# Row sums of six head groups turned on VectorE and spread through DRAM; two FFN products on GpSimd; one weight operation moved

**Trace summary.** How to read it: one execution, slowest core, us unless ns; L and a number is a source line. 1 busy time by engine, 2 the same in 40 slices (tenths; PEclk the granted TensorE clock), 3 DMA queues, 4 the chain that set the end, 5 groups by cost and what they waited for, 6 DMA issues and landing times. The chain is left out here.

```text
span 313.8 us, 6323 instructions; the slowest of 8 cores (311.2 to 313.8 us)
## 1 busy us (share of the span) xinstructions
PE 277.2 (88%) x2273; PEld 189.7 (60%) x2273; DVE 201.4 (64%) x543; ACT 193.4 (62%) x429; POOL 67.6 (22%) x77
## 2 busy tenths in 40 slices
PE   3965869699989999999999998989888898999976
PEld 1621347574665666666676766747766766566755
DVE  3384473338876858585754532886579779877674
ACT  4331893437798877969698864420534558888631
POOL 6000000006563434426160110002001105300000
PEclk9995559789999999999999999999999999999999
DMA  7999999900974929396757999980020000000000
GB/s 175 326 321 365 333 339 300 305 2 18 182 152 93 163 75 230 133 235 138 197 157 231 289 352 335 336 314 4 10 80 0 2 0 0 3 0 3 2 1 17
DMA packets 15525, 48.78 MB, mean 155 GB/s; under 512 B 2214, under 2 KB 5606, under 8 KB 11526
## 3 DMA queue, kind: packets, MB, share of 16 engines
q1 hardware_dynamic: 15302, 48.26, 52.5%
q10 hardware_dynamic: 192, 0.12, 0.2%
HBM read 37.23 MB, written 0.13 MB: 119 GB/s over the span
## 5 line engine op out<-in xcount | busy, mean ns | idle before, releaser
L1242 ACT ACTIVATE scr<-SS,nmax 128x512 f32<-128x512 f32 (+1 forms) x96 | 65.9, 687 | 6.9 <-DVE nmax L1376 6.5
L1376 DVE CUSTOM_DVE_ANT_0 SS<-PS,W 128x512 f32<-128x512 f32 x64 | 43.3, 685 | 27.6 <-PE PS L1035 25.0
L1082 PE MATMUL PS<-ident,scr 128*128 128x128 f32 x352 | 55.4, 277 | 0.8 <-ACT PT L992 0.4
L1082 PEld LDWEIGHTS PS<-ident,scr 128*128 128x128 f32 x352 | 41.0, 140 | 23.9 <-issue 18.5
L290 PE MATMUL PS<-ident 128*128 128x128 f32 x268 | 38.9, 295 | 4.0 <-DVEq L236 1.7
L290 PEld LDWEIGHTS PS<-ident 128*128 128x128 f32 x268 | 35.6, 206 | 7.9 <-DVEq L236 2.1
L341 PE MATMUL PS<-W,hTm 128*8 128x128 f32 x512 | 19.7, 310 | 6.8 <-DMA W<-in_w 5.8
L992 ACT ACTIVATE PT_even<-PS 128x512 f32<-128x512 f32 x32 | 19.1, 596 | 8.7 <-PE PS L1082 8.7
L992 ACT ACTIVATE PT_odd<-PS 128x512 f32<-128x512 f32 x32 | 19.1, 596 | 8.7 <-PE PS L1082 8.7
L321 PE MATMUL PS<-W,mTm 128*8 128x256 f32 x256 | 17.7, 425 | 7.2 <-DMA W<-in_w 6.0
L341 PEld LDWEIGHTS PS<-W,hTm 128*8 128x8 f32 x512 | 14.1, 99 | 11.8 <-DMA W<-in_w 8.1
(11 more groups left out here) (238 smaller groups left out, 541.4 us busy)
## 6 DMA issues: line engine op xcount, KB each, us to landing
W<-in_w SPq DMA_DIRECT2D x31, 1024.0 KB, 16.4
KH_odd<-gat SPq DMA_DIRECT2D x16, 128.0 KB, 3.0
KL_odd<-low_bits SPq DMA_DIRECT2D x16, 128.0 KB, 3.4
wqkv<-in_wqkv SPq DMA_DIRECT2D x1, 1536.0 KB, 24.3
KH_even<-gat SPq DMA_DIRECT2D x12, 128.0 KB, 3.0
KL_even<-low_bits SPq DMA_DIRECT2D x12, 128.0 KB, 3.5
W<-in_w SPq DMA_DIRECT2D x2, 512.0 KB, 34.3
QS_odd<-scr SPq DMA_DIRECT2D x8, 128.0 KB, 3.8
```

Source lines behind the costliest of these rows:

```text
L1082: last = e.transpose(PS[:, 2 + u % 2, k * P:(k + 1) * P], PP[:, u % 4, k * P:(k + 1) * P], ident[:, :])
L1242: e.activation(PP[:, u % 4, 0:wd_], scaled(U)[:, 0:wd_], ACT.Exp, bias=nmax[:, u % 4:u % 4 + 1], scale=-1.0, accum_out=sums[:, n % 2, u:u ...
L1376: e.tensor_tensor_reduce(scaled(U)[:, 0:wd_], PS[:, score_bank(w, U), 0:wd_], bias, scale=scale, scalar=BIG, op0=ALU.add, op1=ALU.min, acc ...
```

**Old kernel.**

| what | value |
| --- | --- |
| median of 3 runs | 318.35 us (317.97 to 332.04) |
| profiled execution | 315.48 us; span 313.8 us on the slowest core, 311.2 us on the fastest |
| busy share of the span | PE 88%, DVE 64%, ACT 62%, POOL 22% |
| PE busy from 95 to 185 us (attention groups) | 90.0 of 90 us, granted clock 1.00 |
| PE busy from 225 to 245 us (FP4 FFN) | 17.1 of 20 us, warm-ups included |
| DMA share from 185 to 200 us | 1.02 |

**Reference program.**

```python
x = x + 0.5 * _L0_ffn_ref(_layernorm(x), ...)      # 32 experts, each picks 8 tokens
x = x + _L0_attn_ref(_layernorm(x), ...)           # 16 heads of 64, 512 tokens, rotary, distance bias
x = x + 0.5 * _L0_ffn_ref(_layernorm(x), ...)
x = x + 0.5 * _L1_ffn_ref(_layernorm(x), ...)      # FP4 of x, w, h
x = x + _L1_attn_ref(_layernorm(x), ...)           # 16 heads of 8, causal
x = x + 0.5 * _L1_ffn_ref(_layernorm(x), ...)

# _L0_attn_ref
attn = jax.nn.softmax(scores + kb[None], axis=-1)
out = jnp.einsum('bhqk,bhkd->bhqd', attn, v)
return out.transpose(0, 2, 1, 3).reshape(Bb, Ss, H * D) @ out_w.T

# _L1_ffn_ref
gate, y = fp4_linear(x, w_gate), fp4_linear(x, w_up)
h = jax.nn.silu(gate) * y
return fp4_linear(h, w_down)     # both sides: blocks of 16, scale = max|x| / 6, rounded to the FP4 grid
```

**Change tried.** Six groups' row sums as DRAM rows, two products on GpSimd, one operation later.

For groups 0 to 5 of the first attention, VectorE turns the reciprocals by four 32 x 32 block transposes, SyncE stores the eight rows of 128 to DRAM and reads them back into RS, each head's row of 512 to 64 partitions. The spread, the TensorE transposes and the ScalarE copy remain for groups 6 and 7 and for the second attention. The key projection no longer waits for `rsum_ready`. In the first FP4 FFN, tiles 2 and 3 are copied out of PSUM by ScalarE and multiplied on GpSimd, and the second warm-up goes from 12 to 8 matmuls. The last operation on the down weights comes after `mTm`.

```diff
-        WARM_LN, ..., WARM_H, WARM_STEP = 3, 3, 2, (20, 13), (7, 12, 21), 1
+        WARM_LN, ..., WARM_H, WARM_STEP = 3, 3, 2, (20, 13), (7, 8, 21), 1
...
             if r == 1:
-                weight_round(e, ch, *down_weight())
+                weight_rounded(e, ch, *down_weight())      # the add and the subtract
             e.wait_ge(s_mps, r + 1)
...
             e.tensor_tensor(mTm[:, :, 0::NR + 1], merged, rc, ALU.mult).then_inc(s_mT, 1)
+
+            if r == 1:
+                weight_done(e, *down_weight())             # times the scale, then_inc(s_wq)
...
+        def pool_multiplies(r, k):
+            return r == 0 and k >= 2
+        def h_value(r, k):
+            return h_buffer(q_e, k) if pool_multiplies(r, k) else h_product(k)
...
+            def up_copy(k):
+                e.wait_ge(s_up, f_tile(r, k) + 1)
+                e.activation(h_value(r, k), h_product(k), ACT.Copy).then_inc(s_upc, 1)
...
                 silu(1)
+                silu(2)
+                up_copy(2)
                 magnitude(0)
-                silu(2)
+                silu(3)
                 magnitude(1)
-                silu(3)
+                up_copy(3)
                 h_t(0)
...
                 for k in (0, 2):
-                    h_prod(k)
+                    if not pool_multiplies(r, k):
+                        h_prod(k)
                     max0 = h_max(k)
-                    h_prod(k + 1)
+                    if not pool_multiplies(r, k + 1):
+                        h_prod(k + 1)
...
+            if r == 0:                                     # fp4_pool
+                for k in (2, 3):
+                    e.wait_ge(s_sg, k + 1)
+                    e.wait_ge(s_upc, k - 1)
+                    e.tensor_tensor(h_value(r, k), h_buffer(f_sg4, k), h_value(r, k), ALU.mult).then_inc(s_hmp, 1)
...
+        ROWS_BY_DMA = (NB[0] - 2, 0)
...
             def proj(n, k):
                 if k == 0:
                     at(e, g_(0, "v_ready"), n - 2)
-                else:
-                    at(e, g_(0, "rsum_ready"), n - 3)
...
-                    if n >= 1 and u == RSUMS_AT:
+                    if n > ROWS_BY_DMA[w] and u == RSUMS_AT:
                         rsums(n - 1)
...
             def recip(n):
                 e.wait_ge(g_(w, "exp_ready"), (n + 1) * NU)
-                e.reciprocal(rsum[:, n % 2, :], sums[:, n % 2, :]).then_inc(g_(w, "recip_ready"), 1)
+                e.reciprocal(rsum[:, n % 2, 0:NU], sums[:, n % 2, :]).then_inc(g_(w, "recip_ready"), 1)
+                if n < ROWS_BY_DMA[w]:
+                    e.wait_ge(g_(0, "recip_ready"), n + 1)
+                    at(e, row_stored, 16 * (n - 1))
+                    for b in range(0, P, 32):
+                        last = e.transpose(rsumT[0:32, n % 2, b:b + 32], rsum[b:b + 32, n % 2, :])
+                    last.then_inc(row_turned, 1)
...
             def out_t(n):
                 e.wait_ge(g_(w, "out_in_psum"), n + 1)
-                e.wait_ge(g_(w, "rsum_ready"), n + 1)
+                if n < ROWS_BY_DMA[w]:
+                    e.wait_ge(row_spread, 32 * (n + 1))
+                else:
+                    e.wait_ge(g_(w, "rsum_ready"), rows(w, n))
...
+        def store_row(e, n):
+            e.wait_ge(row_turned, n + 1)
+            at(e, row_spread, 32 * (n - 1))
+            e.dma_start(row_store[n % 2].rearrange("(u p) -> u p", p=P), rsumT[0:NU, n % 2, :]).then_inc(row_stored, 16)
+
+        def spread_row(e, n):
+            e.wait_ge(row_stored, 16 * (n + 1))
+            at(e, g_(0, "outT_ready"), n)
+            for h in range(2):
+                row = row_store[n % 2, S * h:S * (h + 1)].unsqueeze(0).broadcast_to([64, S])
+                e.dma_start(RS[64 * h:64 * h + 64, :], row).then_inc(row_spread, 16)
...
         def att0_sp(e):
             done = 0
             for n in range(1, NB[0]):
-                for k in (1, 0):
-                    for part in range(2):
-                        stacks(e, n, k, part)
+                for part in range(2):
+                    stacks(e, n, 1, part)
+                if n >= 2:
+                    store_row(e, n - 2)
+                for part in range(2):
+                    stacks(e, n, 0, part)
+                if n >= 2:
+                    spread_row(e, n - 2)
```

More of the change, by code:

```diff
@@ L126, in build @@
         one = sb("one", [P, 1])
-        rsum = sb("rsum", [P, 2, NU])
+        rsum = sb("rsum", [P, 2, 32])
+        rsumT = sb("rsumT", [P, 2, P])
         nmax = sb("nmax", [P, 4])
@@ L304, in xt_act @@
                 e.activation(xT[:, 2 * P * i:2 * P * (i + 1)], PS[:, i, 0:2 * P], ACT.Copy).then_inc(s_xT, 1)
-        WARM_LN, WARM_COPY, WARM_TOP8, WARM_QUANT, WARM_H, WARM_STEP = 3, 3, 2, (20, 13), (7, 12, 21), 1
+        WARM_LN, WARM_COPY, WARM_TOP8, WARM_QUANT, WARM_H, WARM_STEP = 3, 3, 2, (20, 13), (7, 8, 21), 1
         HALF = H1 // 2
@@ L559, in weight_scale, with weight_rounded @@
             weight_magic(e, ch, w, rows, nb)
-        def weight_round(e, ch, w, rows, nb):
+        def weight_rounded(e, ch, w, rows, nb):
             sc, ri, xs, ex, m = weight_operands(rows, nb)
@@ L564, in weight_round, with weight_done @@
             ch(e.tensor_tensor(xs, xs, m, ALU.subtract))
+        def weight_done(e, w, rows, nb):
+            sc, ri, xs, ex, m = weight_operands(rows, nb)
             e.tensor_tensor(blocks(w), blocks(xs), bc(sc, nb), ALU.mult).then_inc(s_wq, 1)
+        def weight_round(e, ch, w, rows, nb):
+            weight_rounded(e, ch, w, rows, nb)
+            weight_done(e, w, rows, nb)
         def gate_up(half):
@@ L604, in h_buffer @@
             return buf[:, k // 2, k % 2 * n:(k % 2 + 1) * n]
+        s_upc, s_hmp = sem("up_copied"), sem("h_ready_pool")
+        def pool_multiplies(r, k):
+            return r == 0 and k >= 2
+        def h_value(r, k):
+            return h_buffer(q_e, k) if pool_multiplies(r, k) else h_product(k)
         def h_product(k):
@@ L803, in h_max @@
             def h_max(k):
-                e.wait_ge(s_hm, f_tile(r, k) + 1)
-                return ch.put(e.tensor_reduce(h_scales(k)[0], blocks(h_product(k)), AX.X, ALU.max, apply_absolute_value=True))
+                if pool_multiplies(r, k):
+                    e.wait_ge(s_hmp, k - 1)
+                else:
+                    e.wait_ge(s_hm, (k, 2 + k)[r] + 1)
+                return ch.put(e.tensor_reduce(h_scales(k)[0], blocks(h_value(r, k)), AX.X, ALU.max, apply_absolute_value=True))
             def h_clamp(k, maxima):
@@ L818, in h_scaled @@
                 ch.till(inverse)
-                e.scalar_tensor_tensor(blocks(h_buffer(q_xs, k)), blocks(h_product(k)), 2.0 ** -22 - 1.0, bc(h_scales(k)[1], NB4),
+                e.scalar_tensor_tensor(blocks(h_buffer(q_xs, k)), blocks(h_value(r, k)), 2.0 ** -22 - 1.0, bc(h_scales(k)[1], NB4),
                                        ALU.mult, ALU.mult).then_inc(s_hx, 1)
@@ L930, in build @@
                  "probsT_ready_dve"))
+        HB = (2, 4)
+        NB = (8, 4)
         QK = ("q", "k")
@@ L936, in g_, with rows @@
             return names[(w, n)]
-        HB = (2, 4)
-        NB = (8, 4)
+        row_turned, row_stored, row_spread = sem("a0_row_turned"), sem("a0_row_stored"), sem("a0_row_spread")
+        row_store = nc.dram_tensor("row_store", (2, NU * P), F32).ap()
+        ROWS_BY_DMA = (NB[0] - 2, 0)
+        def rows(w, n):
+            return n + 1 - ROWS_BY_DMA[w]
         QT = (TB, TO)
@@ L1104, in rsums @@
             def rsums(n):
-                e.wait_ge(g_(w, "recip_spread"), n + 1)
-                at(e, g_(w, "rsum_ready"), n)
+                e.wait_ge(g_(w, "recip_spread"), rows(w, n))
+                at(e, g_(w, "rsum_ready"), rows(w, n) - 1)
                 if w == 0:
-                    e.wait_ge(g_(0, "k_rotated"), min(n + 4, NB[0]))
+                    e.wait_ge(g_(0, "k_rotated"), NB[0])
                 else:
@@ L1245, in rsums @@
             def rsums(n):
-                e.wait_ge(g_(w, "rsum_in_psum"), n + 1)
+                e.wait_ge(g_(w, "rsum_in_psum"), rows(w, n))
                 at(e, g_(w, "outT_ready"), n)
@@ L1310, in att_act @@
                         high1(2 + u // 4, (u - 1) % 3)
-                    if u == RSUMS_COPY_AT and n >= 1:
+                    if u == RSUMS_COPY_AT and n > ROWS_BY_DMA[w]:
                         rsums(n - 1)
@@ L1421, in att_dve @@
             if w == 0:
+                ch(e.memset(rsum[:, :, :], 0.0))
                 ln_dve(e, ch, 1, x, TB)
@@ L1479, in att_dve @@
                 e.wait_ge(g_(w, "out_in_psum"), N + i)
-                e.wait_ge(g_(w, "rsum_ready"), N)
+                e.wait_ge(g_(w, "rsum_ready"), rows(w, N - 1))
                 if w == 0:
@@ L1494, in spread @@
                 e.wait_ge(g_(w, "recip_ready"), n + 1)
-                at(e, g_(w, "rsum_in_psum"), n)
+                at(e, g_(w, "rsum_in_psum"), rows(w, n) - 1)
                 shape = [P, QT[w], HB[w], P // HB[w]]
@@ L1523, in att_pool @@
```

(2 more changed lines are left out.)

**Forecast.** The first attention was taken as bound by TensorE. Savings of 3.4 + 0.45 + 1.0 = 4.9 us off 318.35 gave 313.5 us, with 311.3 to 316.3 us expected in eight cases of ten.

**Outcome.** The edit cost 1.2% of the run time.

The changed kernel took 321.94 us (median of 4 runs, 320.73 to 322.65), the kernel before 318.38 us beside it: a ratio of 1.0122, 95% interval 1.0097 to 1.0148. It is 1.2% slower.

A forecast was written before the change was run, and what follows sets the result against it.

The forecast's parts named there:

- The step that failed: SyncE's weight loads start 1 to 2 us later per group; despite the queue's backlog, TensorE does not wait starting the next stage.
- The way to the other side: Strongest way to a slower kernel: late expert weights make TensorE wait about 7 us in the second expert layer, giving 320.5 us.
- TensorE-bound groups: First attention: removing four row-sum transposes from TensorE gives back 0.56 us in each of six groups, 3.4 us in all.
- Transposes on VectorE for nothing: First attention: the four small transposes on VectorE fall into a stretch where it waited for scores.
- Rows in time: First attention: with store and read some 3 to 4 us each, group 4's RS fills by about 155 us, read about 160.
- Merge: Second expert layer: moving the last down-weight operation behind the masked merge, which TensorE waits for, gives 0.45 us.
- FFN: GpSimd makes the second pair's two products earlier; the pair is ready about 1.0 us sooner, and four fewer warm-ups let TensorE follow.

**Why the prediction was wrong.**

The forecast was 313.5 us, 1.5% faster; the kernel became 1.2% slower.

- **Main cause of the loss.** The held DMA queue makes the FFN's gate weights late, and VectorE waits for them in the second expert layer ahead of a small copy (the second half of the turned hidden values) that TensorE needs. The layer took 16.8 to 21.6 us in place of 15.4 to 16.0. With the rows' read moved behind the weight loads of its round in the queue, all bytes kept, the ratio fell from 1.0122 to 1.0028 and the slowest layer to 17.6 us. Moving this copy ahead of the wait, with the queue as late as ever, turned a kernel at 1.0122 of before into one at 0.9943: 1.8%, or about 5.7 us of 318. Up to 0.6 us of this may be a gain that the kernel before would have had as well, since the copy held TensorE for 0.44 us there on three cores; that was not run.
- **The step that failed.** It was said that the weight loads start 1 to 2 us later, that their queue has a backlog, but that TensorE does not wait for weights at the start of the next stage. The start was 2.5 to 4.0 us later, because SyncE issued a store, stood until it had landed and issued the read ahead of them. And only TensorE's own waits were counted. On the slowest core before, VectorE already waited 2.14 us for the last transfer of that queue, and TensorE already lost 0.44 us behind it, so there was no slack left. On the slowest core after, VectorE waited 6.49 us and TensorE lost 3.42 us, and then TensorE ran at 1.2 GHz for 3.4 us. The groups also took 1.9 us less and the merge 0.4 us less, which made the same landing later in relation.
- **The way to the other side.** A slower kernel by late expert weights, 320.5 us, was named, and the place is right; the carrier was not the expert weights but the gate weights behind them. That the time is near (321.94 us) is in part luck: it was to be 7 us of waiting against 4.9 us of gains, and it was a wait of 1.2 to 3.5 us at the copy, with the clock at half behind it on some cores, and a second loss at the start of the attention, against 3.2 us of gains. The range ended at 316.3 us and left this outcome out.
- **A cost that was not on the list.** The buffers widened for the rows move all SBUF tensors declared later by 1216 bytes per partition. Alone, in the kernel before, this cost 0.79% (2.5 us): the 2 KB packets of the key and query stacks take 166 to 180 ns and not 159 to 160 on even cores, TensorE stands up to 2.3 us at group 1 in place of 1.6, and on three cores its clock halves for 3.4 us. In the changed kernel, placing the buffers elsewhere took the ratio from 1.0122 to 1.0069 (intervals overlap) and, with the copy moved, from 0.9943 to 0.9917 (overlap again).
- **TensorE-bound groups: right in kind, too large.** Forecast 0.56 us in each of six groups, 3.4 us. Measured from the first reciprocal to the last: 97.1 to 95.2 us, 1.9 us; 0.4 us in five groups, and nothing in the first one, which grew by 0.1 us. The 0.56 us was the interval between weight loads. The starts of the matmuls before say 0.44 us:

```profile
141.24 0.60 PE L1114 MATMUL PS<-ident,RB 128*128 128x128 f32 x4
...
141.68 0.60 PE L1082 MATMUL PS<-ident,scr 128*128 128x128 f32 x4
```

- **Transposes on VectorE for nothing: right in the later groups, wrong in the first.** They take 0.84 us per group and were said to fall into a stretch where VectorE waited. In the group behind the first reciprocal they did not: VectorE then ran without a gap until the maximum that TensorE's next scores needed, and TensorE stood 0.39 us, which it did not before. With the row sums back on the old path and no such transposes, this wait is gone. Core 3 after:

```profile
90.83 0.84 DVE L1402 STREAM_TRANSPOSE rsumT<-rsum 32x32 f32<-32x32 f32 x4
...
95.81 0.50 PE L1078 MATMUL PS<-KH_odd,QS_odd 128*128 128x512 f32 x1 [0.39 <-DVE nmax L1424]
```

- **Rows in time: right on most cores, not on the slowest.** Store and read were put at 3 to 4 us each, and the rows of group 4 at about 155 us. On core 3 the store took 6.1 us until the read could be issued at 154.09 us; the rows landed at 157.62 us, and their reader, at 159.63 us, waited 0.32 us for TensorE and for no row. On core 2, the slowest, the rows landed at 161.85 us and their reader began at 161.94 us; the groups 3 and 5 were late there too. This cost little: its eight groups took 95.8 us in place of 95.2, a part of which is the clock at half at their start.
- **Merge: right.** 0.45 us forecast, 11.0 to 10.5 us measured.
- **FFN: right in kind.** 1.0 us forecast, 16.3 to 15.5 us measured, 0.8 us (one core had the clock at half there and took 17.4 us).

So the gains were 1.9 + 0.5 + 0.8 = 3.2 us where 4.9 were forecast (and 0.3 us more between o_sb and the first h maximum, which the kernels with the rows have and the one without them has not, and which is not explained). With the copy moved ahead of the wait and the buffers placed elsewhere, 2.6 us of them reached the slowest core (ratio 0.9917, interval 0.9886 to 0.9948).

**What to carry to other kernels.**

Ask of a transfer queue that is held a little who waits for its last item, on every engine, and what stands behind that wait in the engine's program order: here a 0.3 us copy that TensorE needed stood behind a wait for weights of the next stage. Put work that another engine waits for ahead of waits for data that is not due yet. Read such waits on the slowest core as well: rows that were in time on one core were late on another. A new or wider buffer declared ahead of others moves all their addresses; measure that alone before crediting or blaming the change.

**What the runs showed of the hardware.**

- Moving the tensors of strided SBUF-to-SBUF stacks by 1216 bytes lengthened their 2 KB packets on the even cores from 159 or 160 ns to 165 to 180 ns, and on the odd ones from 151 to 153 ns to 154 to 159 ns, in all five kernels with the shift. In the three kernels with the changed buffers placed elsewhere, eleven of twelve even cores were at 158 to 161 ns. Why is open. The Trainium skill (DMA: Bandwidth & Descriptors, How a descriptor splits into AXI transactions) says that a descriptor that does not start on a 256-byte boundary begins with a transaction from the boundary below it; 1216 is no multiple of 256, so the shift changes where the packets start, but no run here tried other shifts.
- Near 88 us TensorE, at full clock, stood for 1.95 to 2.34 us on 16 cores of the ten traces; 15 of them then ran 3.4 us at 1.2 GHz, and one, which had stood for 2.25 us, stayed at 2.4 GHz. The other 64, which had stood for 0.85 to 1.93 us at the same place, all stayed at 2.4 GHz. In the second expert layer, in the change with either addresses, nine cores waited 2.35 to 3.51 us; six fell to 1.2 GHz and three did not, the longest wait among them.
- In the FFN, one core after and one or two cores in three further kernels with the shorter second warm-up had the clock at half from a start between 237 and 247 us, which cost up to 2.1 us; in the kernels with the long one none had. Three kernels with the shorter one had none either, so whether it is the reason is open.
